# Pacing Pool's row scatters by TensorE's up products, and idle products and earlier injections at the joints of the recurrence rounds

## What was changed

Before the rows of every even tile, Pool waits for the up product of tile 5 + t/2. After each of the last four guess steps come idle products or an early injection; the first injections of each exact round are issued inside the last steps of the round before. The last tile's router product comes behind the first half up product. The waits for the last output additions move from Pool to SyncE.

```diff
+ROWS_FROM = 3
...
         def _(sp):
...
+            def all_added(end):
+                for t in range(end - RING, end):
+                    sp.wait_ge(added[t % RING], outs_of(t + RING))
...
             with sp.If(used > COMMON_TILES):
                 for t in range(COMMON_TILES, SLOT_TILES):
                     turn(TILES + t, t % 2)
+                all_added(SLOT_TILES)
+            all_added(COMMON_TILES)
...
             pool.wait_ge(padded, 16)
             for t in range(TILES):
+                if t % 2 == 0:
+                    waited(up_mm, (ROWS_FROM + AHEAD + t // 2 + 1) * HALVES)
                 waited(row_in[t % RING], 16 * (t // RING + 1))
                 for k in range(TOP):
                     nc.gpsimd.indirect_dma_start(
...
-            def all_added(end):
-                for t in range(end - RING, end):
-                    pool.wait_ge(added[t % RING], outs_of(t + RING))
...
             for t in range(COMMON_TILES):
                 add(t)
-            all_added(COMMON_TILES)
             with pool.If(used > COMMON_TILES):
                 for t in range(COMMON_TILES, SLOT_TILES):
                     add(t)
-                all_added(SLOT_TILES)
...
+            def idle(n):
+                for _ in range(n):
+                    nc.tensor.matmul(PX1[:, 0:P], ones[:], ones[:], start=True, stop=True)
+
             pe.wait_ge(guess_ok, 3)
+            pe.wait_ge(identity_ok, 3)
             for i in range(BLOCKS):
                 for u in range(2):
                     guess_step(i, u)
                     if i + 2 < BLOCKS:
                         project(i + 2, u)
-            pe.wait_ge(identity_ok, 3)
+                    elif i + 1 < BLOCKS:
+                        idle(3)
+                    else:
+                        inject(0, 0, u)
+                        idle(1)
             pe.wait_ge(wh_in, 16)
             pe.wait_ge(h0_in, 16)
-            pe.wait_ge(xproj_ok, K * BLOCKS)
...
-            def inject_first():
-                for m in range(K):
-                    inject(0, 0, m)
...
                     if not final:
-                        inject(1 - p, i + 1, u)
+                        inject(1 - p, 0 if isinstance(i, int) and i + 1 == L // 2 else i + 1, u)
...
                 for i in range(L // 2 - 2, L // 2):
-                    pair(z, h, r, i, i % 2, final=i == L // 2 - 1)
+                    pair(z, h, r, i, i % 2)
...
-            for k in range(K):
-                pe.wait_ge(h_ok[k], SPECULATIVE_ROUNDS * L)
-            router(TILES - 1, TILES).then_inc(logits_mm, 1)
             pe.wait_ge(split_ok, WIDES)
             pe.wait_ge(x_hi_ok, 1)
             pe.wait_ge(x_lo_ok, 1)
             pair_up_half(0, 0, up_mm)
+            for k in range(K):
+                pe.wait_ge(h_ok[k], SPECULATIVE_ROUNDS * L)
+            router(TILES - 1, TILES).then_inc(logits_mm, 1)
```

More of the change, by code:

```diff
@@ L1074, in _, with inject @@
                 project(n // K, n % K)
+            def inject(p, i, m):
+                nc.tensor.matmul(Z[p][m][:, 0:BLOCK], identity[:], xproj[:, m, bass.ds(i * BLOCK, BLOCK)],
+                                 start=True, stop=True)
+            def idle(n):
+                for _ in range(n):
+                    nc.tensor.matmul(PX1[:, 0:P], ones[:], ones[:], start=True, stop=True)
             pe.wait_ge(guess_ok, 3)
+            pe.wait_ge(identity_ok, 3)
             for i in range(BLOCKS):
@@ L1080, in _ @@
                         project(i + 2, u)
-            pe.wait_ge(identity_ok, 3)
+                    elif i + 1 < BLOCKS:
[3 more added lines that the diff above has]
+                        idle(1)
             pe.wait_ge(wh_in, 16)
             pe.wait_ge(h0_in, 16)
-            pe.wait_ge(xproj_ok, K * BLOCKS)
-            def inject(p, i, m):
-                nc.tensor.matmul(Z[p][m][:, 0:BLOCK], identity[:], xproj[:, m, bass.ds(i * BLOCK, BLOCK)],
-                                 start=True, stop=True)
-            def inject_first():
-                for m in range(K):
-                    inject(0, 0, m)
             def router(start, end):
@@ L1168, in round_ @@
                 for i in range(L // 2 - 2, L // 2):
-                    pair(z, h, r, i, i % 2, final=i == L // 2 - 1)
+                    pair(z, h, r, i, i % 2)
             for r in range(1, SPECULATIVE_ROUNDS - 1):
-                inject_first()
                 round_(z_mm, h_ok, r)
             pe.wait_ge(gate_in, 16)
-            inject_first()
             for i in range(L // 2):
                 pair(z_mm, h_ok, SPECULATIVE_ROUNDS - 1, i, i % 2, first=i == 0, final=i == L // 2 - 1, route=True)
-            for k in range(K):
-                pe.wait_ge(h_ok[k], SPECULATIVE_ROUNDS * L)
-            router(TILES - 1, TILES).then_inc(logits_mm, 1)
             pe.wait_ge(split_ok, WIDES)
```

## The program it belongs to

```python
def cond(x, h0, Wx, Wh, b):                 # x (2, 1024, 256)
    xp = x @ Wx + b
    # h[t] = tanh(xp[t] + h[t-1] @ Wh), h[-1] = h0

def ffn(x, shared_w1, shared_w2, experts_w1, experts_w2, gate_w):   # x (2048, 256)
    shared = silu(x @ shared_w1.T) @ shared_w2.T                    # hidden 1024
    top_k_gates, top_k_idx = top_k(x @ gate_w.T, 2)                 # 8 experts
    gates = zeros(T, 8); gates[t, top_k_idx] = softmax(top_k_gates)
    h = einsum('td,ehd->teh', x, experts_w1)
    expert_out = einsum('teh,edh->ted', silu(h), experts_w2)
    return shared + einsum('ted,te->td', expert_out, gates)

return x + ffn(cond(x, cond_1024, Wx, Wh, b), ...)
```

## Where the time went without the edit

| what | value |
|---|---|
| time, median of 3 runs | 389.08 us (388.7 to 390.89) |
| the profiled execution: its time, its span | 388.7 us, 386.7 us |
| TensorE matmul busy | 358.3 us (93%), 2632 instructions |
| chain that ended last, by engine | PE 82%, DVE 6%, issue 5%, DMA 2%, ACT 2%, POOL 1% |
| chain of waits: 24 matmuls of L1136 or L1248 | 2.62 us where the granted clock is 1.00 |
| granted clock of TensorE, whole span | 0.969 |
| DMA | 67.21 MB, 174 GB/s in the mean |

### Profiler output for the unedited kernel

One profiled execution on the slowest core, in us unless ns is written; L12 is line 12 of the kernel. 1 busy time (PEld: TensorE's weight loads), 2 busy tenths in 40 slices (PEclk: granted clock), 3 DMA queues, 4 the chain that ended last, 5 costly groups with the idle time before them and its releaser, 6 DMA issues.

```text
span 386.7 us, 9072 instructions
## 1 busy us (share of the span) xinstructions
PE 358.3 (93%) x2632; PEld 271.5 (70%) x2633; DVE 197.2 (51%) x413; ACT 236.9 (61%) x453; POOL 100.1 (26%) x91
## 2 busy tenths in 40 slices
PE   7979999989995379999999999999999999999992
PEld 6758899969883048887666666666666666666661
DVE  0599999979982349983433333233333323333310
ACT  3878888988743047775465666555666655666640
POOL 1100100000377712420013333332233333223332
PEclk9999999999998559999999999999999999999998
DMA  7999999532354313443499899999999999999993
GB/s 226 428 427 429 424 392 334 179 43 44 95 166 138 127 53 96 111 129 79 97 154 162 152 162 153 157 150 148 149 154 153 152 155 149 142 154 155 151 142 40
DMA packets 133244, 67.21 MB, mean 174 GB/s; under 512 B 115424, under 2 KB 129888, under 8 KB 131936
## 3 DMA queue, kind: packets, MB, share of 16 engines
q1 hardware_dynamic: 125936, 57.73, 60.5%
q0 software_dynamic: 6864, 9.11, 15.4%
q10 hardware_dynamic: 416, 0.00, 0.1%
HBM read 23.68 MB, written 16.53 MB: 104 GB/s over the span
## 4 chain that ended last, share of the span: by engine, by line
PE 82%; DVE 6%; issue 5%; DMA 2%; ACT 2%; POOL 1%; SPq 0%; ACTq 0%; POOLq 0%
PE z L1124 25%; PE py L1260 24%; PE py L1248 12%; PE z L1136 11%; PE z L1153 4%; DVE w_slots L604 3%; PE z L1055 2%; PE z L1087 2%; DVE w_slots L603 2%; DMA space<-x_cols 1%; DMA out<-space 1%; PE py L1055 1%; PE z L1068 1%; ACT space L956 1%; ACT x L878 0%
## 5 line engine op out<-in xcount | busy, mean ns | idle before, releaser
L956 ACT ACTIVATE space<-z,tile_scales 128x512 f32<-128x512 f32 x105 | 71.1, 677 | 73.6 <-PE z L1124 35.9
L1260 PE MATMUL py<-w_slots,space 128*128 x888 | 103.3, 273 | 0.8 <-ACT space L989 0.8
L1124 PE MATMUL z<-w_slots,x 128*128 x444 | 101.7, 379 | 0.0
L1260 PEld LDWEIGHTS py<-w_slots,space 128*128 128x128 f16 x888 | 86.7, 98 | 19.2 <-issue 1.1
L511 POOL DMA_INDIRECT out<-space x37 | 58.0, 1569 | 156.8 <-DMA out<-space 72.5
L1124 PEld LDWEIGHTS z<-w_slots,x 128*128 128x128 f16 x444 | 43.4, 98 | 44.8 <-issue 0.2
L658 DVE SCALAR_TENSOR_TENSOR space<-space,tile_scales 128x512 f16<-128x512 f32 x52 | 38.9, 751 | 59.3 <-ACT space L959 51.3
L658 DVE SCALAR_TENSOR_TENSOR recurrence_w<-space,tile_scales,recurrence_w 128x512 f16<-128x512 f32 x38 | 28.6, 751 | 68.8 <-ACT recurrence_w L959 62.2
L490 POOL DMA_INDIRECT sorted_rows<-states_rows,space x32 | 35.9, 1121 | 64.0 <-issue 44.3
L1136 PE MATMUL z<-x,w_slots 128*128 128x256 f16 x384 | 46.9, 278 | 6.0 <-issue 4.3
L604 DVE SCALAR_TENSOR_TENSOR w_slots<-w_slots,w_scale 128x1024 f16<-128x1024 f32 x36 | 46.2, 1284 | 1.2
(11 more groups left out here) (127 smaller groups left out, 238.4 us busy)
## 6 DMA issues: line engine op xcount, KB each, us to landing
w_slots<-weights SPq DMA_DIRECT2D x8, 2048.0 KB, 31.9
sorted_rows<-pad_row SPq DMA_DIRECT2D x1, 5070.0 KB, 59.4
w_slots<-weights SPq DMA_DIRECT2D x2, 1024.0 KB, 9.6
space<-x_rows SPq DMA_DIRECT2D x8, 256.0 KB
out<-space SPq DMA_DIRECT2D x8, 256.0 KB
space<-x_cols SPq DMA_DIRECT2D x3, 512.0 KB, 9.1
x<-sorted_rows SPq DMA_TRANSPOSE x39
space<-recurrence_w SPq DMA_TRANSPOSE x38
```

Of the source, the lines that this page charges most:

```text
L956: nc.scalar.activation(hidden[:, p, h * BANK:(h + 1) * BANK], Z[p][h][:], ACT.Silu, scale=tile_scale(g, 0)).then_inc(hidden_ok, 1)
L1124: last = nc.tensor.matmul(Z[u % 2][h][:], x16[:, u, x_part, k], weight(f, k * HID + h * BANK, BANK, part), start=k == 0 and x_part == 0 an ...
L1260: last = nc.tensor.matmul(PY[p][:, 0:D], hiddenT[:, p, low, q], weight(f, MATRIX + q * D, D, part), start=q == 0 and not low and part == 0 ...
```

## A guess before measuring

TensorE was taken to bound the kernel almost everywhere, but not between 117 and 142 us. 389.1 - 17.4 (stall) - 0.5 (joints and SyncE's waits) = 371.2 us, range 366.5 to 380.

## Measured

Run time went down by 4.3%.

| | before | after |
|---|---|---|
| median of 12 runs | 390.0 us (387.68 to 392.68) | 372.77 us (371.06 to 375.48) |
| ratio | | 0.9569, 95% interval 0.9537 to 0.9601 |
| the profiled execution: time, span | 388.7, 386.7 us | 375.0, 373.0 us |

What follows compares the result with a forecast made beforehand.

Steps and rivals of the forecast that it cites:

- The size of the stall: TensorE's shared up and down products from 117.14 us: 20.4 us lost, one stall of about 3 left, gain 17.4.
- Pool's dense launches cause it: Between 117 and 142 us, Pool's back-to-back row launches were taken to cause TensorE's gaps, 20.4 us lost in all.
- TensorE's instruction supply starves: Between 117 and 142 us TensorE waits only for its own issue; dense rows were taken to starve its instruction supply.
- Pool stops when TensorE falls behind: With rows tied to up products, Pool stops when TensorE starves; a stall ends after one burst and some 2 us.
- the joints: Between the recurrence's rounds: the four injections at 48.94 us take 1.03 us, of which perhaps 0.4 is saved.
- the last waits, moved from Pool to SyncE: At the kernel's end, SyncE's waits for the last output additions were held worth up to 0.3 us.
- The strongest way to slower: Every paced row burst starves TensorE for 5.06 us, eight times: 40.5 instead of 20.4, giving 409 us; chance of slower 0.04.

## Afterwards

### Why the prediction was right

The change made the kernel faster from 390.0 to 372.77 us, ratio 0.9569 (0.9537 to 0.9601), because it cut a stall of TensorE among the shared expert's products that Pool's row launches brought about: it cost 20.4 us in the trace of the old kernel and 4.3 us in that of the changed one. Pool's waits for TensorE's up products alone, added to the old kernel, gave 373.04 us; the changed kernel without them took 390.24 us. That is the whole of it.

- *The size of the stall.* The prediction took 20.4 us for it: 19.2 us in which 48 products took 24.44 us instead of 5.24, and 1.2 us at half clock. It expected one stall of some 3 us to be left, a gain of 17.4. In the profiled run of the changed kernel the stall and the half clock behind it cost 4.3 us (12.15 us for three groups that need 7.86), and the waits alone measured 17.9 us (390.92 to 373.04). Right, in size too.
- *That Pool's dense launches cause it.* Right, and now shown: with gaps put between the launches, and no wait for TensorE anywhere, TensorE's products from 105 to 161 us ran without one pause. That this kernel took 392.95 us all the same has another reason: its last row left 17.6 us later than the changed kernel's (175.59 against 158.03), and TensorE waited 19.13 us for the experts' first tile. With smaller gaps that wait was 6.97 us and the time 379.73. Half the bytes in each row changed nothing (392.74 us, beside 391.51 for the old kernel), so it is the launch and not the amount of its data.
- *That TensorE's instruction supply starves.* This step is not borne out. The instruction packets of 16,384 bytes come once for some 240 to 280 of TensorE's products and weight loads, in the stall as outside it. In the old kernel none fell into the stall, and the first one behind it came 1.3 us after TensorE flowed again; in the changed kernel without Pool's waits one came at 128.3 us, inside the stall, which lasted until 141.79. What the old kernel's trace does show is that TensorE's semaphore updates were late as well: one by 19.9 us and one by 14.9, where 0.05 us is usual, so that ScalarE waited 19.95 us for a product that was done. Which path the launches share with TensorE's issue and updates stays open. The sum did not hang on it.
- *That Pool stops when TensorE falls behind.* Right, but half of it. In the changed kernel Pool waited once among its launches, 1.34 us up to 128.0, and TensorE was flowing at 127.25; from then on 20 launches in 32 us, 1.58 us apart, disturbed nothing. With only the first of the eight waits kept, three runs of four took 373.6 to 376.0 us: the later start of the rows is often enough. In the traces the first row leaves at 102.53 us in the old kernel and at 105.31 with this one wait; counted from the same up product of TensorE (96.19 and 96.09 us) it is 2.9 us later, as in the changed kernel (107.64 and 98.42). In the fourth, 385.69 us, the stall ran until Pool had no rows left. So dense launches without a wait do not always bring the long stall. What decides whether it sets in was not found.
- *That the joints (idle products and early injections between the rounds of the recurrence) bring 0.4 us, and the last waits, moved from Pool to SyncE, up to 0.3.* Too small to tell from the times: without Pool's waits all the rest measured 0.9988 (0.9946 to 1.0031). From the last scatter's start to the end of the span it is 5.58 us after and 6.08 before; the three traces with SyncE's waits have 5.3 to 5.7 us there and the five without 6.1 to 6.6, so these waits look worth somewhat more than 0.3. The shared expert's first up product begins at 77.5 to 78.1 us in the three traces with the joints and at 77.9 to 80.4 in the five without, a spread too wide to name a gain of 0.4.
- *The strongest way to slower*, that each paced burst of four launches starves TensorE for its 5 us, did not happen: in the changed kernel's trace one of eight bursts did, for 2.6 us.

### What to carry to other kernels

When several engines stand still at once without a wait that the profile can name, look for the one that kept working: here it was Pool, and TensorE came back 2.3 us after the last launch of Pool's dense run had ended. Break up a long run of Pool's indirect DMAs, best by a wait for the work that it must not disturb, and see that the last of them still leaves in time: gaps that were too wide gave all of the 20 us back as a wait for data. When a change that should remove a cost leaves the time as it was, look in the trace whether the cost is really still there.

### What the runs showed of the hardware

- Launches of 128 rows each by Pool, 1.28 to 1.42 us apart for 8 to 13 us, were followed by a stall of TensorE in the traces of the old and the changed kernel; at 1.58 us apart in the mean (the later part of the changed kernel), 1.88 and 2.27 none followed. These traces give no sharp limit: the last six launches of the changed kernel, 1.31 us apart for 6.5 us, disturbed nothing, and behind six like them in the old kernel with Pool's waits added TensorE paused for 0.67 us. In the stalls of the old and the changed kernel TensorE went on by one to four products at a time, and its updates came up to 19.9 us late.
- Pool launches faster when VectorE is idle: 0.96 us for 11 of the 14 launches in the stall (1.04 in the mean), where VectorE did 4.63 us of work in 20.9, and 1.31 us in the mean (26.21 us for 20) where VectorE was busy for 29.04 of 32 us. The page "SBUF — State Buffer" of the Trainium skill, section "SBUF: two separate sides", says that VectorE's two-port operations lock GpSimd out of the ports through which it writes its descriptors; the traces agree in direction, but do not show which of VectorE's operations here are of that kind. If so, a stall feeds itself: TensorE stops, VectorE has nothing to do, Pool launches at its fastest. That is argued, not shown.
- The page "Runtime: NRT & Kernel Launch" of the Trainium skill, section "Instruction fetch mechanics", says that instructions are fetched in blocks of 16 KiB, 256 instructions, ahead of their use. The traces agree, with 16 packets of 16,384 bytes, among the shared expert's products one for some 240 to 280 of TensorE's instructions.
- The granted clock fell to 0.50, the lower level of 1.2 GHz, while TensorE stalled in the old kernel, and behind the wait of 19.13 us twelve products took 5.01 us, against 2.75 at 2.4 GHz.
